# Order of the transposes, gate matmuls and genre matmul at the start of a mixture-of-experts kernel

## The diff under test

The second half of x is turned right behind the first, ahead of layer1(0). The gate matmuls of both halves stand together ahead of layer1(1), and the genre matmul comes after layer1(1). VectorE makes the second `x_lo` ahead of the copy of the bias columns. The gate's weights and rms_w are fetched by DMAs that ScalarE issues as its first instructions, and no longer in the middle of SyncE's queue.

```diff
@@ block.sync
             sp.dma_start(bias_rows[NB:NB + E, :], b3).then_inc(bias_loaded, 16)
-            sp.dma_start(wg_raw[:, :], wg_W).then_inc(gate_w_loaded, 16)
-            sp.dma_start(rms_col[:, :], rms_w.rearrange("(p o) -> p o", o=1)).then_inc(gate_w_loaded, 16)
             load_weights(1, 0, 0)
@@ block.scalar
         def _(act):
+            act.dma_start(wg_raw[:, :], wg_W).then_inc(gate_w_loaded, 16)
+            act.dma_start(rms_col[:, :], rms_w.rearrange("(p o) -> p o", o=1)).then_inc(gate_w_loaded, 16)
+
             def high_part(l, expert, nth, slot):
@@ block.vector
                 .then_inc(wg_split, 1)
+            x_low(1)
             dve.wait_ge(bias_cols_ps, 1)
             dve.tensor_copy(bias_all[:, :], z2[0][:, 0:NB + E]).then_inc(bias_cols_ready, 1)
-            x_low(1)
@@ block.tensor
             transpose_x(0)
+            transpose_x(1)
             pe.wait_ge(x_hi_ready, 1)
             pe.wait_ge(w_lo_ready[0], 1)
@@
-            transpose_x(1)
             pe.wait_ge(bias_loaded, 48)
             pe.transpose(z2[0][:, 0:NB + E], bias_rows[:, :], ident[0:NB + E, 0:NB + E]).then_inc(bias_cols_ps, 1)
             pe.wait_ge(wg_split, 1)
             gate(0)
+            gate(1).then_inc(logits_ps, 1)
+            layer1(1)
             pe.wait_ge(genre_lhs_ready, 2)
             pe.matmul(o_ps[1][:, 0:E], genre_lhs[:, :], genre_rhs[:, :], start=True, stop=True).then_inc(gate_bias_ps, 1)
-            pe.wait_ge(x_lo_ready, 2)
-            layer1(1)
-            gate(1).then_inc(logits_ps, 1)
             early_layer2(0)
```

## The computation

```python
var = mean(x * x, -1)
xn = rms_w * (x * rsqrt(var + EPS))
gate = xn @ wg_W + wg_b + (genre_embed @ gg_W + gg_b)     # genre_embed: one row per batch
gate_w = softmax(gate)
cw = ...                                                  # gate_w where among the top 2, else 0
h1 = relu(x @ W1[e] + b1[e])                              # 128 -> 256, for e in 0..7
h2 = relu(h1 @ W2[e] + b2[e])                             # 256 -> 256
out_e = h2 @ W3[e] + b3[e]                                # 256 -> 128
cond = sum_e out_e * cw[e]
y = fp8_gemm(cond, kernel) + bias                         # 128 -> 128
return x + y
```

## Baseline

| | |
|---|---|
| median of three runs | 121.78 us |
| the profiled execution | 120.19 us, span of its trace 118.4 us |
| TensorE busy | 102.5 us (87%) |
| VectorE busy | 97.0 us (82%) |
| ScalarE busy | 77.8 us (66%) |
| GpSimd busy | 46.5 us (39%) |
| the chain that ended last | TensorE 78%, VectorE 10%, ScalarE 4%, issue 3% |

### One profiled run, no edit

The page is one execution under the profiler, slowest core; times in us unless marked ns, Lnnn a source line. Parts: engine busy times, 40 slices in busy tenths (PEclk is TensorE's granted clock), DMA queues, the critical chain, the costliest instruction groups (busy, mean ns, idle before and its releaser), DMA issues.

```text
span 118.4 us, 1432 instructions
## 1 busy us (share of the span) xinstructions
PE 102.5 (87%) x434; PEld 79.9 (67%) x434; DVE 97.0 (82%) x140; ACT 77.8 (66%) x123; POOL 46.5 (39%) x67
## 2 busy tenths in 40 slices
PE   6794999998699999999999999999999999954030
PEld 2473878875586888788887878887888887722020
DVE  1558288456699988599999999999999998899972
ACT  4347806999882835995868786868667596740730
POOL 7718850981964003145350705080512200062180
PEclk9999558999999999999999999999999999999755
DMA  3577300112849992310230041001000000000005
GB/s 123 116 215 185 101 0 0 36 61 57 316 154 271 388 397 74 116 61 6 69 108 0 0 114 63 0 0 44 6 0 0 0 0 0 0 0 0 0 3 177
DMA packets 8535, 9.65 MB, mean 82 GB/s; under 512 B 1640, under 2 KB 7120, under 8 KB 8528
## 3 DMA queue, kind: packets, MB, share of 16 engines
q1 hardware_dynamic: 8400, 9.56, 25.0%
q0 software_dynamic: 128, 0.00, 0.1%
HBM read 9.01 MB, written 0.56 MB: 81 GB/s over the span
## 4 chain that ended last, share of the span: by engine, by line
PE 78%; DVE 10%; ACT 4%; issue 3%; POOL 1%; DVEq 0%; ACTq 0%
PE z L802 48%; PE o_ps L802 17%; PE z L839 2%; PE z L787 2%; PE z L840 2%; PE z L845 2%; DVE x_tok L780 1%; DVE weighted L656 1%; POOL w_lo L339 1%; PE misc L794 1%; ACT h_hi L456 1%; ACT x_hi L462 1%; ACT h L457 1%; DVE total L748 1%; DVE q_v L672 1%
## 5 line engine op out<-in xcount | busy, mean ns | idle before, releaser
L339 POOL TENSOR_TENSOR w_lo<-w_raw,w_hi 128x256 fp32r<-128x256 f32 (+1 forms) x23 | 28.8, 1267 | 51.3 <-ACT w_hi L425 51.3
L433 ACT ACTIVATE h<-z,bias_all 128x512 f32<-128x512 f32 x32 | 20.9, 688 | 11.7 <-PE z L802 11.7
L587 DVE TENSOR_TENSOR h_lo<-h,h_hi 128x1024 fp32r<-128x1024 f32 x16 | 19.9, 1244 | 4.3 <-ACT h_hi L437 4.2
L445 ACT ACTIVATE h<-z,bias_all 128x512 f32<-128x512 f32 x28 | 18.6, 679 | 7.3 <-PE z L802 4.5
L630 DVE TENSOR_TENSOR h_lo<-h,h_hi 128x1024 fp32r<-128x1024 f32 x14 | 20.5, 1464 | 2.4 <-ACT h_hi L471 2.0
L802 PE MATMUL z<-h_lo,w_hi 128*128 128x512 f32 x56 | 22.3, 397 | 0.0
L802 PE MATMUL z<-h_hi,w_lo 128*128 128x512 f32 x56 | 22.2, 396 | 0.0
L802 PE MATMUL z<-h_hi,w_hi 128*128 128x512 f32 x56 | 22.1, 395 | 0.0
L437 ACT ACTIVATE h_hi<-h 128x1024 fp32r<-128x1024 f32 x16 | 17.0, 1062 | 0.5
L638 DVE CAST h_hi<-h 128x1024 fp32r<-128x1024 f32 x12 | 15.3, 1276 | 1.7 <-ACT h L445 1.5
L802 PE MATMUL o_ps<-h_hi,w_hi 128*128 128x512 f32 x32 | 13.2, 412 | 1.5 <-DVE h_lo L646 1.4
(11 more groups left out here) (139 smaller groups left out, 140.8 us busy)
## 6 DMA issues: line engine op xcount, KB each, us to landing
cw_bc<-cw_by_expert SPq DMA_DIRECT2D x8, 512.0 KB, 6.4
w_raw<-in_L_cond_W_dram SPq DMA_DIRECT2D x16, 128.0 KB, 2.3
w_raw<-in_L_cond_W_dram SPq DMA_DIRECT2D x8, 256.0 KB, 2.9
x_tok<-in_x_dram SPq DMA_DIRECT2D x2, 256.0 KB, 3.0
out_dram<-x_tok SPq DMA_DIRECT2D x1, 256.0 KB, 2.0
out_dram<-x_tok SPq DMA_DIRECT2D x2, 128.0 KB, 2.0
bias_rows<-in_L_cond_b_dram SPq DMA_DIRECT2D x2, 8.0 KB
k_raw<-in_L_ffn_kernel_dram SPq DMA_DIRECT2D x1, 32.0 KB, 3.0
```

Source lines behind the costliest of these rows:

```text
L339: pool.tensor_tensor(w_lo[l][:, slot, :, :], w_raw[l][:, slot, :, :], w_hi[l][:, slot, :, :].bitcast(F32), ALU.subtract).then_inc(w_lo_rea ...
L433: act.activation(h1[:, slot, m, :], z1[m][:, :], ACT.Relu, bias=bias_cols[:, 0, expert, m:m + 1])\
L445: act.activation(h2[:, slot, m, :], z2[m][:, :], ACT.Relu, bias=bias_cols[:, 1, expert, m:m + 1])\
L587: dve.tensor_tensor(h1_lo[:, slot, :, :], h1[:, slot, :, :], h1_hi[:, slot, :, :].bitcast(F32), ALU.subtract).then_inc(h1_lo_ready, 1)
```

## A guess before measuring

TensorE was taken to set the pace: layer2(0) ends 5.1 us earlier (1.8 the gap, about 3 the half clock), less 0.2 us for the late half of x. 121.8 - 4.9 = 116.9 us, range 115.2 to 120.4.

## On the chip

The edit saved 4.5% of the run time.

The changed kernel took 116.25 us (median of four executions, 114.8 to 120.66), the kernel before 121.09 us beside it (median of four). The ratio is 0.9545, with a 95% interval of 0.9417 to 0.9672: 4.5% faster. Executions of one kernel differ here by 2 to 6 us, and ratios with an interval are taken from the faster ones alone, so that they are not the ratios of the medians.

The account below looks back on a forecast made before the run.

Parts of the forecast that it names:

- The terms of the sum: TensorE from the bias transpose's end at 7.7 us to layer2(0)'s end near 14.2 us instead of 19.35, 5.1 us earlier.
- The clock's term: TensorE behind the gap ahead of the genre matmul: about 3 us won by avoiding the half clock of about 7 us.
- the gate matmuls and layer1(1) at full clock: On TensorE from 7.7 us: gate(0) 1.05 us, gate(1) 1.05 instead of 1.5, layer1(1) 1.4.
- an alternative at 119.9 us: TensorE's clock falls all the same, the sixteen gate matmuls being small; only the gap and some order are won.
- The late half of x: Ahead of layer1(0): turning x's second half first delays it some 0.3 us; 0.2 us taken off the gain.
- The routing chain on VectorE: Ends some 2.6 us earlier, ahead of the transpose that needs it, which TensorE would reach at 19.8 instead of 24.9.
- The further wait for a w_lo: After layer2(0): 1.36 us for a w_lo whose w_hi ScalarE reaches late; it should shift with everything else.
- The strongest way to slower: Gate's small packets hold up x by 1 us, the clock falls one stretch earlier: 124.5 us; slower by over 2%: 0.05.

## Looking back

### Why the prediction was right, and what it missed

The main cause of the gain: in the kernel before, TensorE stood still for 1.83 us ahead of the genre matmul, for a tile that VectorE made only after the sums of squares, and its clock then ran at half for 7 us. The change removes the standstill, and with it half of the half clock or all of it, depending on the execution. With matmuls of no use in the gap alone, the clock stayed full and the span fell from 118.4 to 115.3 us, so that 3.1 us are the clock; that kernel took 117.09 us (ratio 0.9712, 0.9618 to 0.9806), the changed one 116.25 us (0.9545, 0.9417 to 0.9672).

- **The terms of the sum.** The prediction put 1.8 us on the gap and about 3 us on the half clock. The clock's term measured 3.1 us, as said. With the clock full, layer2(0) was to end near 14.2 us, 5.1 us earlier. In an execution of the changed kernel with only the genre matmul put back ahead of layer1(1), TensorE went on behind it at 14.43 us, 4.75 us earlier than the kernel before; layer2(0) took 2.8 us there, as summed, the sixteen gate matmuls 1.9 us and not 2.1. The forecast of 116.9 us lies 0.65 us above the measured 116.25, and some of that is luck: 116.25 is the middle between executions of 115.28 and 117.23 us, of which the second had the fall of the clock that the sum left out, and the sum started from 121.8 us, while the kernel before had medians of 120.14 and 120.18 us in the later measurements.
- **The step that missed: the gate matmuls and layer1(1) at full clock.** In both profiled executions of the changed kernel the clock still fell, at about 10.4 us, behind the sixteen small gate matmuls, and came back near 13.7 us. layer1(1) took 2.39 us and not 1.4, the genre matmul 0.5 and not 0.2, layer2(0) 3.4 and not 2.8. Together with a start 0.5 us late, behind a first stretch of layer1(0) still at half clock, this held layer2(0)'s end at 16.4 us instead of 14.2, and that execution's gain at 3.0 us. Why it fell stays open: with the genre matmul alone put back, the same sixteen matmuls at full clock were followed by no fall. The prediction had this case, but as an alternative at 119.9 us, as if the half clock would then last as long as before. It lasted half as long, and the executions with the mean clock of these two (0.943 to 0.945) took 117.1 to 117.3 us; those at 0.960 to 0.963 took 114.8 to 115.8, but for one of 120.66 us. Both kinds occur, and the median lies between. The page "TensorE: Matmul & The Clock Gate" of the Trainium skill (Part 1) says that the moment of the first rise varies from execution to execution of one kernel; the traces agree, with the first 0.23 us pitch near 7.1 and near 6.9 us in two executions of the changed kernel. The kernel before and the one with the genre matmul alone moved give TensorE the same work up to 8.5 us, and there it came near 5.8 us and only past 9.2 us.
- **The late half of x.** A price of 0.3 us was put on turning it first. TensorE waited 0.32 us for it, and layer1(0) started at 5.86 instead of 5.46 us. With the transposes put back behind layer1(0) the kernel was not faster but slower: 117.87 against 116.17 us by the medians, 115.78 against 114.89 by the lowest times. So the earlier x_lo seems worth more than its price, though the intervals of the two (0.952 to 0.9795 and 0.9428 to 0.9672) overlap.
- **The routing chain on VectorE.** It was to end 2.6 us earlier and stay ahead of the transpose that needs it. It stayed ahead, but in the execution with the clock full it ended at 19.46 instead of 20.53 us, 1.1 us earlier: one of its instructions (`chosen`, L618 before and L619 after) took 1.4 us instead of 0.23; why is open. And layer3(0) then waited 0.42 us for the low part of h2, which VectorE makes behind the routing. That cut the lead of 4.75 us to 4.1. The further wait for a w_lo, which was to shift with everything else, shrank from 1.36 to 0.70 us and gave it back, and the span was 4.7 us shorter.
- **The strongest way to slower.** The gate's small packets were to hold up x by 1 us. They held up the first weights by 0.5 us between the traces with and without the fetches there, off the path. With the fetches back on SyncE's queue the kernel took 115.3 us (ratio 0.958, 0.956 to 0.9601): no difference from the changed kernel that these runs can tell.
- **Which part of the change carries the gain.** Moving the genre matmul alone behind layer1(1) gave 117.78 us against 120.14 (0.980 by the medians). Putting it back in the changed kernel cost nothing that shows: 115.9 us (0.9611, 0.956 to 0.9661), lowest 114.84 us, with no wait left in its trace, because the gathered gate matmuls fill it. Either reorder does the work; the early transposes add something near 1 us by the lowest times, which the intervals don't confirm.

### What to carry to other kernels

Price an idle gap on TensorE with the half clock behind it: here 1.8 us of waiting drew 3.1 us more. Read the pitch of equal matmuls for the clock, since the column of granted clock read 1.00 where passes ran at half pitch. A test with useless matmuls in the gap separates the two costs cheaply, and an in-order engine should be handed the work whose inputs are ready before the one small matmul that waits on a long chain elsewhere.

### What the runs showed of the hardware beyond that

A busy TensorE is not enough to keep its clock. In the changed kernel sixteen passes of 8 or 16 columns, back to back from 8.1 to 10.1 us, were followed by a fall at 10.4 us with TensorE never idle since 5.09 us; eight passes of 512 columns, put into the gap of 1.83 us of the kernel before, were not. But the sixteen were followed by a fall in only three of the four traces in which they ran at full clock. In the fourth, with the genre matmul right behind them, the clock stayed at 1.00. What decides it stays open. And the same kernel ran in distinct steps of time with the mean granted clock of the execution: for the changed kernel 117.1 to 117.3 us at 0.943 to 0.945, and 114.8 to 115.8 us at 0.960 to 0.963, so that single traces of it differ by about half of the change's whole effect. One execution broke this, with 120.66 us at 0.961. A trace of the changed kernel with its second transposes put back (120.54 us, 0.960) shows how that can be: its passes ran at half pitch up to 16.9 us, where the column of granted clock read 1.00.
